# First attention: three rows of a group laid side by side in two buffers, and the next pair's tables and weights fetched in parts over five groups

## The diff under test

The two buffers swap two of their axes: the three turned rows of a group that go to one quarter now lie one after the other (3 x 1 KB) in both source and destination. TensorE's matmul, VectorE's turn and ScalarE's copy read and write the new order through their access patterns. The fetch of pairs 2 to 7 is cut in five: behind the moves of the first five groups of a pair go 384 columns of each head's table, and behind the first three also one weight slice.

```diff
-        flat = held.enter_context(nc.sbuf_tensor("flat", [P, FLAT_RING, FLAT_ROWS, QUADS, PER_QUAD], FP32))
-        probsT = held.enter_context(nc.sbuf_tensor("probsT", [P, GROUP_RING, 2 * PER_GROUP, QUADS, PER_QUAD], FP32))
+        flat = held.enter_context(nc.sbuf_tensor("flat", [P, FLAT_RING, QUADS, FLAT_ROWS, PER_QUAD], FP32))
+        probsT = held.enter_context(nc.sbuf_tensor("probsT", [P, GROUP_RING, QUADS, 2 * PER_GROUP, PER_QUAD], FP32))
...
+            def load_part(pair, part):
+                parity = pair % 2
+                sources = (Wq[:, pair * P:(pair + 1) * P], Wkv[:, pair * P:(pair + 1) * P],
+                           Wkv[:, L0_HEADS * DH + pair * P:L0_HEADS * DH + (pair + 1) * P])
+                if part < 3:
+                    sp.dma_start(W[:, parity, part, :], sources[part]).then_inc(weights_in[parity], 16)
+                lo, width = part * TABLE_PART, TABLE_PART
+                for h in range(2):
+                    sp.dma_start(table[:, parity, h, lo:lo + width],
+                                 toeplitz_rows(S.bias_vec, 2 * pair + h, lo, width)).then_inc(tables_in[parity], 16)
...
-                        sp.dma_start(probsT[dst * BLOCK:(dst + 1) * BLOCK, G % GROUP_RING, 1:4, src, :],
-                                     flat[src * BLOCK:(src + 1) * BLOCK, G % FLAT_RING, :, dst, :]).then_inc(moved[G % 2], 16)
+                        sp.dma_start(probsT[dst * BLOCK:(dst + 1) * BLOCK, G % GROUP_RING, src, 1:4, :],
+                                     flat[src * BLOCK:(src + 1) * BLOCK, G % FLAT_RING, dst, :, :]).then_inc(moved[G % 2], 16)
...
-                if part == 0 and 0 < pair < L0_PAIRS - 1:
-                    sp.wait_ge(biased, 2 * TILE_STEPS * BATCH * pair)
-                    load(pair + 1)
+                if part < TABLE_PARTS and 0 < pair < L0_PAIRS - 1:
+                    if part == 0:
+                        sp.wait_ge(biased, 2 * TILE_STEPS * BATCH * pair)
+                    load_part(pair + 1, part)
...
-                                         probsT[:, slot, 2 * h:2 * h + 2, :, kb * BLOCK:(kb + 1) * BLOCK],
+                                         probsT[:, slot, :, 2 * h:2 * h + 2, kb * BLOCK:(kb + 1) * BLOCK].rearrange("p q s j -> p s q j"),
...
-                    dve.wait_ge(tables_in[parity], 32 * (u // 4 + 1))
+                    dve.wait_ge(tables_in[parity], 32 + 32 * TABLE_PARTS * (u // 4))
...
-                dve.transpose(flat[:, G % FLAT_RING, 2 * h + s - 1, :, :].rearrange("p q (k j) -> p q k j", j=BLOCK),
+                dve.transpose(flat[:, G % FLAT_RING, :, 2 * h + s - 1, :].rearrange("p q (k j) -> p q k j", j=BLOCK),
...
-                act.activation(probsT[:, G % GROUP_RING, s, :, :].rearrange("p q (k j) -> p k q j", j=BLOCK),
+                act.activation(probsT[:, G % GROUP_RING, :, s, :].rearrange("p q (k j) -> p k q j", j=BLOCK),
```

More of the change, by code:

```diff
@@ L31, with toeplitz_rows @@
     pass
-def toeplitz_rows(vec, head):
-    row = vec[ds(head, 1), 0:TABLE_W]
-    return bass.AP(row.tensor, row.offset, [[1, P], [1, TABLE_W]])
+def toeplitz_rows(vec, head, first=0, width=TABLE_W):
+    row = vec[ds(head, 1), first:first + width]
+    return bass.AP(row.tensor, row.offset, [[1, P], [1, width]])
 def backwards(tensor, last, n):
@@ L193, in bias_attention @@
     COPIES = PROJ + V_PARTS
+    TABLE_PARTS = 5
+    TABLE_PART = TABLE_W // TABLE_PARTS
     sem = nc.alloc_semaphore
```

## The computation

```python
q, k, v = split_heads(x @ Wq), *split_heads(x @ Wkv)        # 16 heads of 64
sim = einsum('bhid,bhjd->bhij', q, k) * 64 ** -0.5
sim = sim + rel_bias(rel_emb, n)                            # 1024 x 1024 per head, a function of j - i
out = einsum('bhij,bhjd->bhid', softmax(sim), v) @ Wo + bo
```

## Where the time went without the edit

| | |
|---|---|
| median of 3 runs | 1401.15 us |
| profiled execution | 1405.52 us, span 1403.6 us |
| TensorE busy over the span | 1222.0 us, 87% |
| VectorE busy | 975.3 us, 69% |
| GpSimd busy | 591.4 us, 42% |
| ScalarE busy | 650.0 us, 46% |
| hardware DMA queue | 139042 packets, 128.60 MB, 35.6% of 16 engines' span |
| packets under 512 B / under 2 KB / all | 22556 / 136160 / 139143 |
| moves `probsT<-flat` | 1024 DMAs of 96.0 KB, 2.2 us from issue to landing |
| table fetches | 16 DMAs of 960.0 KB, 7.3 us from issue to landing |

### Its profile

How to read it: one execution, slowest core, us unless ns; L and a number is a source line. 1 busy time by engine, 2 the same in 40 slices (tenths; PEclk the granted TensorE clock), 3 DMA queues, 4 the chain that set the end, 5 groups by cost and what they waited for, 6 DMA issues and landing times. The chain is left out here.

```text
span 1403.6 us, 20925 instructions
## 1 busy us (share of the span) xinstructions
PE 1222.0 (87%) x7037; PEld 734.9 (52%) x7037; DVE 975.3 (69%) x2159; ACT 650.0 (46%) x1290; POOL 591.4 (42%) x344
## 2 busy tenths in 40 slices
PE   5899899998998989999986799996799987966565
PEld 2345555454554545545544566663477666845444
DVE  4788688787887878878882544446577787173796
ACT  2666466564655656656651222222577771012221
POOL 1776567675766666766671000000133332010143
PEclk9999999999999999999998699997899996576597
DMA  5355756657557575575554000000000001010000
GB/s 171 98 145 145 196 147 180 162 143 195 149 148 194 144 195 147 144 194 148 146 145 109 23 24 12 22 12 24 9 1 2 3 1 46 19 27 1 0 8 22
DMA packets 139143, 129.87 MB, mean 93 GB/s; under 512 B 22556, under 2 KB 136160, under 8 KB 138992
## 3 DMA queue, kind: packets, MB, share of 16 engines
q1 hardware_dynamic: 139042, 128.60, 35.6%
HBM read 26.64 MB, written 1.23 MB: 20 GB/s over the span
## 5 line engine op out<-in xcount | busy, mean ns | idle before, releaser
L435 POOL TENSOR_TENSOR probs<-probs,row_inv 128x1024 f32<-128x1024 f32 x256 | 479.2, 1893 | 229.4 <-DVE row_inv L389 229.4
L443 ACT ACTIVATE probs<-probs,neg_max 128x1024 f32<-128x1024 f32 x256 | 293.6, 1148 | 286.3 <-DVE neg_max L385 286.3
L385 DVE CUSTOM_DVE_ANT_0 probs<-scores,bias_table 128x1024 f32<-128x1024 f32 x256 | 301.1, 1211 | 30.4 <-PE scores L275 29.3
L341 PE MATMUL out_ps<-probsT,v 128*64 128x256 f32 x2048 | 260.9, 399 | 32.9 <-issue 26.9
L275 PE MATMUL scores<-kT,qT 64*128 64x512 f32 x1024 | 256.0, 618 | 14.9 <-DVE neg_max L385 14.5
L395 DVE STREAM_TRANSPOSE flat<-probs 128x1024 f32<-128x1024 f32 x192 | 234.0, 1231 | 44.3 <-DMA probsT<-flat 44.0
L341 PEld LDWEIGHTS out_ps<-probsT,v 128*64 128x64 f32 x2048 | 143.4, 141 | 185.6 <-issue 107.0
L275 PEld LDWEIGHTS scores<-kT,qT 64*128 64x128 f32 x1024 | 88.7, 187 | 133.0 <-issue 72.2
L548 PE MATMUL hidden_ps<-XT,w 128*128 128x512 f32 x256 | 118.2, 605 | 0.7 <-DVE hidden L618 0.7
L721 POOL TENSOR_TENSOR l_probs_n<-l_probs,l_inv 128x1024 f32<-128x1024 f32 x32 | 60.5, 1892 | 112.4 <-DVE l_inv L847 112.4
L1068 POOL MEMSET XLT<- 128x64 f32 x4 | 0.4, 151 | 233.8 <-POOLq L115 233.8
(11 more groups left out here) (267 smaller groups left out, 1615.1 us busy)
## 6 DMA issues: line engine op xcount, KB each, us to landing
probsT<-flat SPq DMA_DIRECT2D x1024, 96.0 KB, 2.2
bias_table<-bias_vec SPq DMA_DIRECT2D x16, 960.0 KB, 7.3
w<-in_L_ffn_w SPq DMA_DIRECT2D x16, 128.0 KB, 2.1
X<-in_L_attn_x SPq DMA_DIRECT2D x2, 512.0 KB, 5.0
w_qkv<-in_L_attn_Wkv SPq DMA_DIRECT2D x16, 64.0 KB, 2.0
w2s<-in_L_ffn_w SPq DMA_DIRECT2D x8, 128.0 KB, 2.3
slot_rows<-rank_dram SPq DMA_DIRECT2D x2, 512.0 KB
out<-X SPq DMA_DIRECT2D x4, 256.0 KB, 2.3
```

Source lines behind the costliest of these rows:

```text
L341: last = pe.matmul(out_ps[h * DH:(h + 1) * DH, cols], v[:, b, kb, h * DH:(h + 1) * DH], probsT[:, slot, 2 * h:2 * h + 2, :, kb * BLOCK:(kb ...
L385: dve.tensor_tensor_reduce(probs[:, m % RING, h, :], scores[:, h, :], table[:, parity, h, t * P:t * P + SEQ], -1.0, 3e38, ALU.add, ALU.min ...
L435: pool.tensor_tensor(probs[:, m % RING, h, :], probs[:, m % RING, h, :], inv[:, m % RING, h:h + 1].broadcast_to([P, SEQ]), ALU.mult).then_ ...
L443: act.activation(probs[:, m % RING, h, :], probs[:, m % RING, h, :], ACT.Exp, bias=neg_max[:, m % RING, h:h + 1], scale=-1.0, accum_out=su ...
```

## Forecast, written ahead of the run

TensorE was taken to bound the attention between fetches. Per fetch 3.6 us idle plus 1.7 us clock, 32 us for six, less 2 us for issues and small waits, gave 1371 us, 8 times in 10 between 1361 and 1391 us.

## On the chip

Change in run time: +1.1%.

The kernel is slower: 1417.24 us (median of 4, 1415.27 to 1418.43) against 1401.97 us, ratio 1.0109, 95% interval 1.0082 to 1.0137. The profiled execution took 1416.72 us, its span is 1415.0 us.

What follows compares the result with a forecast made beforehand.

Steps and rivals of the forecast that it cites:

- eight more issues per fetch and the small waits left cost 2 us in all: SyncE's added issues for the cut fetches, with the small waits left, were taken off the 32 us gain as 2 us.
- a move's issue would fall from 599 toward the 432 ns of a table fetch: On SyncE, one run per partition on both sides shortens a move's issue from 599 toward 432 ns, making room for added issues.
- TensorE bounds the attention between the fetches: In the first attention, where no fetch is under way, TensorE sets the pace, busy 42.00 of 42.00 us.
- the long waits of 5 us behind each fetch would go: VectorE's turns wait 5.31 and 5.26 us for moves behind 1.9 MB of tables; cutting that lump in five removes these waits.
- the prediction's own division: About 0.4 MB per part, at 289 GB/s less the moves' 148, is under 3 us of extra traffic in a 10.6 us group.
- The 32 us priced for them: Behind each fetch, 3.6 us of TensorE idle time and 1.7 us of clock return: 5.3 us, 32 us for six fetches.
- The fallback: If a move's issue stays at 599 ns, SyncE paces groups with a part at 10.9 us; only some 10 to 20 us won.
- the new strides change no duration: VectorE's turn, ScalarE's copy and the value matmul keep runs of 32 elements, so their durations stay the same.
- The strongest way to the other side: Value matmul reads some 8% slower, adding 20 us; with 10 us won, near 1411 us. Slower overall had chance 0.05.

## Afterwards

### Why the prediction was wrong

**The main cause.** The loss is SyncE's issue time. The cut fetch needs 13 DMAs for a pair instead of 5, and SyncE already issued moves without a break: 16 moves take it at least 10.1 us of the 10.6 us that TensorE needs for a group. With two table parts behind them a group takes SyncE at least 11.2 us, with a weight slice too 11.7 us, and it is SyncE that then sets the pace. With the fetches issued by ScalarE instead (weights behind the first group, tables in five parts), the kernel takes 1376.79 us, 0.978 of the kernel before; issued by SyncE the same fetches give 1413.26 us, a ratio of 1.006. With an eighth of the table bytes and all issues by SyncE it still takes 1414.83 us, a ratio of 1.005. So it is the count of issues, not the bytes. The time from the first move of a pair to the first of the next says the same, on average over the six pairs with a fetch: in the new layout 128 issues of SyncE a pair take 85.4 us without fetches and 85.5 us with fetches by ScalarE, 133 issues (one lump) 88.8 us, and 141 issues (parts, weights first) 92.4 us, with full and with narrow tables.

**That eight more issues per fetch and the small waits left cost 2 us in all.** This term of the sum failed. From start to start an added issue takes about 0.5 to 0.6 us, and on an issuer without a pause the 48 added ones cost some 26 us, an estimate from the timelines. Measured: with the parts alone, in the old layout, the kernel took 1427.79 us, 24 us above the 1403.9 us of the kernel before, run beside it.

**That a move's issue would fall from 599 toward the 432 ns of a table fetch.** This step failed and carried the forecast, since it was to make room for the added issues. The issue measured 592 ns, with a third of the runs. The 432 ns were read from the wrong neighbours: those table fetches stood behind other fetches. The first fetch behind a move is a weight slice of 64 KB in one run per partition, and it took 581 to 588 ns in the changed kernel and a median of 586 ns before the change. That row was in the trace of the kernel before, and it says that one run per partition does not buy a short issue (ns min/median/max, first and last start in us):

```profile
L240 SPq DMA_DIRECT2D w_qkv<-in_L_attn_Wkv x16: 424/438/711, 20.0 to 597.0; - x16
L240 SPq DMA_DIRECT2D w_qkv<-in_L_attn_Wq x8: 356/586/2312, 19.6 to 595.9; - x8
```

**That TensorE bounds the attention between the fetches.** Half true: without any fetch for pairs 2 to 7 it was busy 119.79 of 120 us and the kernel took 1373.45 us. But SyncE issued 751 moves there in 500.43 us, 10.66 us for 16, without a pause. It is a second resource at its limit, and the busy shares do not list it, since issuing counts as no engine's work.

**That the long waits of 5 us behind each fetch would go.** They went: the longest wait of a turn for a move is 2.1 us instead of 6.1. (A part with a weight slice is 0.46 MB, so the prediction's own division gives 3.3 us of extra traffic and not under 3; nothing hung on it.) The 32 us priced for them were a fair size for removing a fetch's cost altogether: without fetches the kernel is 2.2% faster than before, and so it is with the fetches issued by ScalarE. But a part of that cost is the issuing, which a cut keeps: in the kernel before the five DMAs of a fetch hold SyncE from 416.62 to 419.23 us, 2.6 us, or 16 us for six fetches.

```profile
416.62 0.59 SPq L240 DMA_DIRECT2D w_qkv<-in_L_attn_Wq  x1
417.25 0.92 SPq L240 DMA_DIRECT2D w_qkv<-in_L_attn_Wkv  x2
418.22 0.91 SPq L242 DMA_DIRECT2D bias_table<-bias_vec  x2
419.23 86.85 SPq L250 DMA_DIRECT2D probsT<-flat  x128
```

**The fallback, 10 to 20 us won if the issue stays at 599 ns.** Its condition came true and its price did not. It set the loaded group at 10.9 us, from 16 x 599 ns plus three times 0.43. The pitch from issue to issue is 0.63 us, not the record's length, and the weight slice takes 0.58: 10.1 + 0.6 + 1.0 = 11.7 us, as SyncE's timeline of the changed kernel shows (421.62 to 433.37 us). Three such groups and two without a weight slice, at 11.3 us, come to 4.7 us over 10.6 for a pair, for six pairs 28 us, where the fallback's 10.9 us would give 9 us. The fetches of the changed kernel cost 44 us in all (1417.24 against 1373.45 us without any); the other 16 us were not divided further, and the late third weight slice has a part in them. The fallback also let the full gain of the vanished lump stand, although the issues that replaced it fill the same line.

**The weights' landing, which the prediction left out.** Behind three groups of moves the third slice is issued at 445.85 us, while TensorE has run out of work at about 444. Six waits of 2.9 to 4.5 us, 23.6 us in all, look like the whole loss in the trace. They are not: with all slices behind the first group the waits are gone and the kernel is at 1413.26 us, 4 us less by the medians and 0.5% by the ratios, because VectorE's turns then wait 59.5 instead of 25.2 us.

**That the new strides change no duration.** True: 16 value matmuls still take 1.95 us, a turn 1231 ns, ScalarE's copy 1007 ns. The layout by itself, with the fetch in one lump, made the kernel 0.6% faster (1396.21 us). The strongest way to the other side, slower value matmuls, put the kernel near 1411 us; the time came out near that, but these matmuls had no part in the loss.

**What the trace of the kernel before could have told.** In the Trainium skill, Perfetto Trace Analysis, section "What 'DMA-bound' means", one form of a DMA-bound kernel is an issuing engine whose sequencer track is solid DMA slices, and these slices are the making of descriptors, not the movement of data. The trace agrees: the kernel before shows 128 issues in 86.85 us without a hole, while its 16 DMA engines are busy 63% from 50 to 750 us. The Trainium skill's DMA: Bandwidth & Descriptors, section "Issuing engines are not separate DMA queues", says that DMAs of all issuers run on the same 16 engines and that several issuers save only the time of starting a DMA, usually small. The first half fits the trace: with the fetches on ScalarE, five moves that SyncE issued beside a part, from 424.7 to 427.3 us, landed in 3.7 to 4.5 us, the five from 420.9 to 423.4 us in 2.1 to 2.2 us. As to the second, here the saved starting time was worth 36 us by the medians and 2.8% by the ratios, so the measurement decides against "small".

**What stays open.** How the layout's 0.6% divides between 7 ns less per issue and 0.1 us earlier landing was not tried. Nor was the changed fetch by ScalarE on the old layout. Why a single issue sometimes takes up to 2.1 us, no run shows.

### What to carry to other kernels

Before cutting a DMA into parts, add up the issuer's pitch: issues per period times the mean start-to-start time, against the period of the bounding engine. Where that sum comes near the period (here 10.1 of 10.6 us by the median pitch, 10.66 us by the mean), another DMA costs its full issue time, whatever its bytes; here the cure was another issuer, and smaller parts made it worse. A wait that a trace shows last can be the place where an earlier lag comes out: take it away in one run before calling it the cause.

### What the runs showed of the hardware

The bytes of a DMA did not set its issue time: table parts of 192 KB took a median of 449 ns to issue and those of 24 KB 450 ns, both issued by SyncE with the weights first. What stands ahead in the queue counted most. These are the weight slices of the kernel with the weights first (ns min/median/max, first and last start in us); all have the same shape, the one of Wq stands behind a move, the first of Wkv behind that of Wq and the second behind the first:

```profile
L252 SPq DMA_DIRECT2D w_qkv<-in_L_attn_Wkv x12: 432/436/449, 145.2 to 606.5; - x12
L252 SPq DMA_DIRECT2D w_qkv<-in_L_attn_Wq x6: 580/588/589, 144.6 to 605.4; - x6
```

In the changed kernel, where each slice stands behind a move, all take 581 to 591 ns. Why a move makes the next issue longer, the runs don't show.

The number of runs counted where no move stood ahead. Behind another move, one of 96 runs of 1 KB took 599 ns and one of 32 runs of 3 KB 592 ns; right behind a table fetch the same two took 591 and 513 ns (the kernel before, then the changed one):

```profile
L250 SPq DMA_DIRECT2D probsT<-flat x1: 591/591/591, 419.2 to 419.2; - x1
L263 SPq DMA_DIRECT2D probsT<-flat x1: 513/513/513, 423.3 to 423.3; - x1
```

Fetches on ScalarE's queue delayed the landing of the moves beside them (3.7 to 4.5 us instead of 2.2 between 424.7 and 427.3 us) but not their issue: SyncE issued 750 moves in 500.31 us with these fetches under way, and 751 in 500.43 us without any.
